# Cross attentions with their score halves in three banks and a third bank of maxima, and the third attention's keys split over two stage heads

### What is the reference?

```python
x = x + L0_xattn(layernorm(x), ctx, ...)   # 16 heads of 16, RMS-normed q and k, two kinds of keys
                                           # (257 image rows, 1344 text rows), one softmax each, summed
x = x + L0_ffn(...)                        # has a causal self attention of its own
x = x + L1_xattn(...)                      # a decayed sum over the context, one vector
x = x + L1_ffn(...)                        # 64 experts of 64, top 8, and a shared one
x = x + L2_xattn(layernorm(x), mask, ctx)  # 32 heads of 8: masked self attention with rope, plus
                                           # tanh(gate) * softmax(q k_ctx) v_ctx over all 1601 rows
x = x + L2_ffn(...)
x = x + L3_xattn(layernorm(x), ctx)        # linear attention:
#   k, v = split(ctx @ Wkv.T);  k = where(k > 0, k + 1, exp(k))
#   kv_summary = einsum('bhsd,bhse->bhde', k, v);  k_sum = k.sum(-2)
#   attn = q @ kv_summary / (q @ k_sum + 1e-6), gated, @ Wo.T
x = x + L3_ffn(...)
```

### Which lines change?

It does six things. (1) The scores of a tile are made in two halves of 512 columns, which go round three banks (0, 1, 2), with an exponential for each half; the maxima may use a third bank (4, 5, 3), and a tile's passes are dealt in three portions. (2) The copy of the values out of bank 6 (`evacuate`) goes from VectorE to ScalarE. (3) In layer 0 the maxima of both kinds of keys go through one chain of four operations, where each kind had its own four. (4) Of the 13 key tiles of x3 the first 9 stay in the head of f1; the others go to the head of x2, between its own steps, through banks 3 and 6. (5) Their weights are loaded later, to the place of the queries of f0, and the tile buffers lie elsewhere. (6) The last masked sums go from the f1 stage into the self attention of x2, and the fourth query stack of x2 goes to bank 4.

```diff
+        MAX_BANKS = (4, 5, 3)
         def max_bank(cx, count):
-            return bank((EARLY_BANKS if count < cx.early_total else (4, 5))[count % 2])
+            if count < cx.early_total:
+                return bank(EARLY_BANKS[count % 2])
+            return bank(MAX_BANKS[(count - cx.early_total) % 3])
...
-                    nc.tensor.wait_ge(mx_free, self.w.up(mx_free))
+                    late = self.count >= cx.early_total
+                    nc.tensor.wait_ge(mx_free, self.w.up(mx_free) - (1 if late else 0))
...
-            def scores(g, kt):
+            def scores(g, kt, half):
...
-                for s in range(4):
-                    col = s * 256
-                    nh = cx.hg // 4
-                    ins = nc.tensor.matmul(PS[:n, 2 * (e % 2) + col // 512, col % 512:col % 512 + 256],
+                if half and e:
+                    nc.tensor.wait_ge(p_ready, w.same(p_ready, 1))
+                nh = cx.hg // 4
+                for s in (2 * half, 2 * half + 1):
+                    ins = nc.tensor.matmul(bank((2 * e + half) % 3)[:n, s % 2 * 256:s % 2 * 256 + 256],
...
             def values(g, kt):
-                nc.tensor.wait_ge(p_ready, w.up(p_ready))
+                nc.tensor.wait_ge(p_ready, w.up(p_ready, 2))
...
-                    scores(g, kt)
+                    scores(g, kt, 0)
+                    max_passes(cx.plan[kt] // 3)
+                    scores(g, kt, 1)
                     max_passes(cx.plan[kt] // 2)
...
-                    max_passes(cx.plan[kt] - cx.plan[kt] // 2)
+                    max_passes(cx.plan[kt] - cx.plan[kt] // 2 - cx.plan[kt] // 3)
...
         att_act:
-                    nc.scalar.wait_ge(st_full, w.up(st_full))
                     nc.scalar.wait_ge(pv_done, w.up(pv_done))
-                    nc.scalar.activation(cx.p[e % 2][:n, :], PS[:n, 2 * (e % 2):2 * (e % 2) + 2, :].rearrange("p a b -> p (a b)"),
-                                         ACT.Exp).then_inc(p_ready, 1)
+                    for half in range(2):
+                        nc.scalar.wait_ge(st_full, w.up(st_full))
+                        nc.scalar.activation(cx.p[e % 2][:n, half * 512:half * 512 + 512], bank((2 * e + half) % 3)[:n, :],
+                                             ACT.Exp).then_inc(p_ready, 1)
+                    if kt == 0 and g:
+                        evacuate(g - 1, 1)
...
         MaxReduces.maxima:
-                for t in range(ty):
-                    link(w, nc.vector.tensor_copy(QNm[:, :, :, t, 0], cx.nm[:, :, :, t]))
-                    link(w, nc.vector.tensor_tensor(cx.nr[:, :, :, t], cx.nm[:, :, :, t], QNm[:, :, :, t, 0], ALU.subtract))
-                    link(w, nc.vector.tensor_copy(QNm[:, :, :, t, 1], cx.nr[:, :, :, t]))
-                    last = nc.vector.tensor_tensor(QNm[:, :, :, t, 2], cx.nr[:, :, :, t], QNm[:, :, :, t, 1], ALU.subtract)
...
+                link(w, nc.vector.tensor_copy(QNm[:, :, :, :, 0], cx.nm))
+                link(w, nc.vector.tensor_tensor(cx.nr, cx.nm, QNm[:, :, :, :, 0], ALU.subtract))
+                link(w, nc.vector.tensor_copy(QNm[:, :, :, :, 1], cx.nr))
+                nc.vector.tensor_tensor(QNm[:, :, :, :, 2], cx.nr, QNm[:, :, :, :, 1], ALU.subtract).then_inc(qn_ready, 1)
...
         att_dve:
-                    if kt == 1 and g:
-                        evacuate(g - 1)
...
         x2_pe:
+            x3_keys_pe(HERE, HERE + 1)
             nc.tensor.wait_ge(phase_end, w.up(phase_end))
...
-            key_stacks_pe(w, x2s)
+            x3_keys_pe(HERE + 1, HERE + 2)
+            key_stacks_pe(w, x2s, [0])
+            x3_keys_pe(HERE + 2, HERE + 3)
+            key_stacks_pe(w, x2s, [1])
+            x3_keys_pe(HERE + 3, HERE + 4)
+            nc.tensor.wait_ge(kt_free[0], w.same(kt_free[0], 1))
             nc.tensor.wait_ge(qn_ready, w.up(qn_ready))
             q_stacks_pe(w, x2)
-            self_pe(w, x2s)
+            x3_keys_pe(HERE + 4, len(CTX_TILES) + 2)
+            self_pe(w, x2s, lambda: nc.tensor.wait_ge(sum_sb, w.same(sum_sb, 1)))
...
+        HERE = 9
-        X3_PE = (3, 4, 5, 15)
-        X3_ACT = (0, 3, 5, 13)
+        X3_PE = (3, 4, 5, HERE)
+        X3_ACT = (0, 3, 5, HERE)
+        def kv_bank(t):
+            return bank(KV_BANKS[t % 3] if t < HERE else (3, 6)[t % 2])
...
         x3_keys_pe:
-                        nc.tensor.wait_ge(feat_ready, t - 2)
+                        nc.tensor.wait_ge(feat_ready, t - 2 if t < HERE + 2 else t - 1)
```

More of the change, by code:

```diff
@@ L412, in q_stack_act, with self_keys_act @@
             nc.scalar.sem_inc(tr_free, 1)
-        def self_keys_act(w, sx, kn_of):
+        def self_keys_act(w, sx, kn_of, side=None):
             nc.scalar.wait_ge(kn_ready, w.up(kn_ready, 2))
@@ L418, in self_keys_act @@
                 split_k_act(w, kn_of(t), sx.KNv[t], P, sx.H, sx.e)
+            if side:
+                side(0)
             for t in range(2):
                 key_stack_out(w, act_copy, sx, t, 0)
+                if side:
+                    side(t + 1)
             w.skip(kt_full[1], 2)
@@ L679, in att_pe, with att_act, evacuate @@
             out_transposes(cx.quads - 1)
-        def att_act(w, cx):
+        def att_act(w, cx, over=None):
             nt = len(cx.tiles)
+            def evacuate(g, more):
+                off = 0 if cx.kinds == 2 else (g % 2) * 256
+                nc.scalar.wait_ge(pv_done, w.same(pv_done, more))
+                nc.scalar.activation(cx.pvs[:, off:off + 256 * cx.kinds], bank(6)[:, off:off + 256 * cx.kinds],
+                                     ACT.Copy).then_inc(pvs_ready, 1)
             q_stack_act(w, cx, cx.QTm[0], qt_ready)
@@ L696, in att_act @@
                         q_stack_act(w, cx, cx.QTm[(g + 1) % 2], qt_ready)
+            evacuate(cx.quads - 1, 2)
+            if over:
+                nc.scalar.sem_inc(over, 1)
             skip_tr(w)
@@ L727, in maxima, with att_dve @@
                     link(w, nc.vector.tensor_reduce(cx.nm[:, :, :, 0], cx.mpart[:, :, :, :], AX.X, ALU.max, negate=True))
-                for t in range(ty):
-                    link(w, nc.vector.tensor_copy(QNm[:, :, :, t, 0], cx.nm[:, :, :, t]))
-                    link(w, nc.vector.tensor_tensor(cx.nr[:, :, :, t], cx.nm[:, :, :, t], QNm[:, :, :, t, 0], ALU.subtract))
-                    link(w, nc.vector.tensor_copy(QNm[:, :, :, t, 1], cx.nr[:, :, :, t]))
-                    last = nc.vector.tensor_tensor(QNm[:, :, :, t, 2], cx.nr[:, :, :, t], QNm[:, :, :, t, 1], ALU.subtract)
-                    if t < ty - 1:
-                        link(w, last)
-                last.then_inc(qn_ready, 1)
+                link(w, nc.vector.tensor_copy(QNm[:, :, :, :, 0], cx.nm))
+                link(w, nc.vector.tensor_tensor(cx.nr, cx.nm, QNm[:, :, :, :, 0], ALU.subtract))
+                link(w, nc.vector.tensor_copy(QNm[:, :, :, :, 1], cx.nr))
+                nc.vector.tensor_tensor(QNm[:, :, :, :, 2], cx.nr, QNm[:, :, :, :, 1], ALU.subtract).then_inc(qn_ready, 1)
                 skip_tr(w)
-        def att_dve(w, cx, finish, mx, late=None, over=None):
+        def att_dve(w, cx, finish, mx, late=None):
             nt, ns, ty = len(cx.tiles), len(cx.spans), cx.kinds
             reduces = mx.reduces
[L743 to L746, removed]
             def outputs(g):
@@ L764, in att_dve @@
                         late()
-            evacuate(cx.quads - 1)
-            if over:
-                nc.vector.sem_inc(over, 1)
             outputs(cx.quads - 1)
@@ L792, in __init__, with self_pe @@
                 self.QNv = self.QN.rearrange("p i s (g c) -> p i (s g) c", c=wdt)
-        def self_pe(w, sx):
+        def self_pe(w, sx, sums_out=None):
             copied = w.same(pt_ready)
@@ L851, in self_pe @@
                     values((u - 6) // 4)
+                if sums_out and u == 8:
+                    sums_out()
                 if u % 4 == 0 and u >= 8:
@@ L875, in self_act, with self_dve @@
             w.skip(spv_done, 2)
-        def self_dve(w, sx, mask, finish):
+        def self_dve(w, sx, mask, finish, sums=None):
             def masked(u):
@@ L892, in self_dve @@
                     masked(u)
+                if sums and u == 3:
+                    sums()
                 if u >= 7 and u % 4 == 3:
@@ L1087, in build @@
         f0_w = qkvo_w
+        f0_Z_at = a.at
         f0_Z, f0_x1, f0_h = (a.cut([2, D]) for _ in range(3))
         f0_xT, f0_HT = a.cut([2, S]), a.cut([2, S])
+        f0_q_at = a.at
         f0_q, f0_k = a.cut([2, D]), a.cut([2, D])
+        f0_aT_at = a.at
         f0_aT = a.cut([2, S])
@@ L1099, in build @@
         f0_inter = a.cut([8, S])
-        x3_kv = a.cut([2, 512])
         assert a.at <= x0.rest_at
-        a = Arena(x3_keys_at)
-        x3_ke, x3_kr, x3_km = ([a.cut([D]) for _ in range(KEY_BUFS)] for _ in range(3))
-        x3_vm = [a.cut([2, P + 1]) for _ in range(KEY_BUFS)]
+        x3_kv = arena[:, f0_q_at:f0_q_at + 1024].rearrange("p (c n) -> p c n", c=2)
         a = Arena(x0_after)
```

(53 more changed lines are left out.)

### Where does the old version spend its time?

One profiled execution on the slowest core, in us unless ns is written; L12 is line 12 of the kernel. 1 busy time (PEld: TensorE's weight loads), 2 busy tenths in 40 slices (PEclk: granted clock), 3 DMA queues, 4 the chain that ended last, 5 costly groups with the idle time before them and its releaser, 6 DMA issues.

```text
span 701.3 us, 10956 instructions; the slowest of 8 cores (693.1 to 701.3 us)
## 1 busy us (share of the span) xinstructions
PE 577.3 (82%) x4296; PEld 371.5 (53%) x4296; DVE 386.0 (55%) x1059; ACT 323.4 (46%) x542; POOL 75.8 (11%) x106
## 2 busy tenths in 40 slices
PE   2588689988856789889999997689879999967698
PEld 1244334433335556645888885455434555555597
DVE  2778877875636732251433335875787888133512
ACT  1477636556713832164111113596644665843331
POOL 5122100000000000047700000001110000000031
PEclk9999869999956779989999998699996999979699
DMA  8800000000031000110355552000016000075000
GB/s 255 274 29 1 1 0 1 2 1 2 1 135 80 1 0 1 56 58 0 93 153 165 151 167 76 0 2 1 1 30 241 1 2 2 2 213 226 1 1 8
DMA packets 14180, 42.71 MB, mean 61 GB/s; under 512 B 2592, under 2 KB 3360, under 8 KB 13232
## 3 DMA queue, kind: packets, MB, share of 16 engines
q1 hardware_dynamic: 14128, 42.01, 18.8%
HBM read 41.87 MB, written 0.13 MB: 60 GB/s over the span
## 4 chain that ended last, share of the span: by engine, by line
PE 64%; DVE 22%; ACT 9%; issue 3%; DMA 1%; POOL 1%; DVEq 0%; SPq 0%; ACTq 0%; POOLq 0%
PE PS L638 8%; DVE arena L710 7%; PE PS L607 7%; PE PS L482 5%; PE PS L622 5%; PE PS L1392 4%; PE PS L1395 4%; PE PS L1401 4%; PE PS L335 4%; PE PS L1430 3%; PE PS L1451 3%; PE PS L1856 2%; PE PS L1434 2%; DVE arena L507 2%; ACT arena L869 1%
## 5 line engine op out<-in xcount | busy, mean ns | idle before, releaser
L710 DVE TENSOR_REDUCE arena<-PS 128x1 f32<-128x401 f32 (+2 forms) x256 | 137.9, 571 | 29.4 <-PE PS L607 25.7
L691 ACT ACTIVATE arena<-PS 128x1024 f32<-128x1024 f32 (+2 forms) x108 | 110.5, 1024 | 61.3 <-PE PS L622 60.0
L607 PE MATMUL PS<-arena 128*128 128x401 bf16 (+2 forms) x256 | 84.8, 365 | 24.0 <-DVE arena L710 21.1
L638 PE MATMUL PS<-arena 128*9 128x128 f32 (+4 forms) x1280 | 68.4, 316 | 4.1 <-DVE arena L746 2.6
L510 ACT ACTIVATE arena<-PS 128x1024 bf16<-128x1024 bf16 (+4 forms) x51 | 45.1, 887 | 50.4 <-PE PS L498 26.2
L622 PE MATMUL PS<-arena 128*128 128x256 bf16 (+1 forms) x432 | 67.6, 280 | 0.0
L607 PEld LDWEIGHTS PS<-arena 128*128 128x128 bf16 x256 | 24.0, 99 | 75.8 <-DVE arena L710 60.3
L622 PEld LDWEIGHTS PS<-arena 128*128 128x128 bf16 (+1 forms) x432 | 40.5, 100 | 20.9 <-issue 12.2
L1503 ACT ACTIVATE arena<-PS 128x256 f32<-128x256 f32 x33 | 12.7, 386 | 75.8 <-PE PS L1392 75.8
L1660 DVE TENSOR_TENSOR arena<-arena,PS 128x256 f32<-128x256 f32 x33 | 13.9, 422 | 58.3 <-PE PS L1396 58.3
L498 PEld LDWEIGHTS PS<-identb,arena 128*128 128x128 bf16 (+3 forms) x496 | 31.8, 105 | 22.5 <-issue 14.1
(11 more groups left out here) (313 smaller groups left out, 955.2 us busy)
## 6 DMA issues: line engine op xcount, KB each, us to landing
ring<-in_chunks_f SPq DMA_DIRECT2D x38, 416.0 KB, 3.7
arena<-in_chunks_f SPq DMA_DIRECT2D x20, 416.0 KB, 12.9
arena<-in_chunks_f SPq DMA_DIRECT2D x13, 288.0 KB, 6.9
arena<-in_mlp_f SPq DMA_DIRECT2D x1, 2048.0 KB, 11.4
ctxT<-in_ctxT SPq DMA_DIRECT2D x1, 1601.0 KB, 18.3
arena<-in_w_x SPq DMA_DIRECT2D x1, 1536.0 KB, 11.8
arena<-in_v_x SPq DMA_DIRECT2D x1, 1152.0 KB, 12.7
qkvo_w<-in_w_f SPq DMA_DIRECT2D x1, 1024.0 KB, 19.0
```

Of the source, the lines that this page charges most:

```text
L607: nc.tensor.matmul(max_bank(cx, self.count)[:, 0:m], cx.QT[:, head, i * P:(i + 1) * P], cx.kT[:, head * 16 // cx.H, k0:k0 + m], start=True ...
L638: ins = nc.tensor.matmul(bank(6)[32 * at:32 * at + cx.e + 1, off + u * W:off + (u + 1) * W], cx.V[:n, kt, cx.hg * g + h, :], cx.p[e % 2][: ...
L691: nc.scalar.activation(cx.p[e % 2][:n, :], PS[:n, 2 * (e % 2):2 * (e % 2) + 2, :].rearrange("p a b -> p (a b)"), ACT.Exp).then_inc(p_ready, 1)
L710: nc.vector.tensor_reduce(cx.mpart[:, i, h, c:c + 1], max_bank(cx, self.count)[:, 0:m], AX.X, ALU.max).then_inc(mx_free, 1)
```

### How long did it take before?

| what | value |
|---|---|
| median of 3 runs | 704.08 us |
| the profiled execution: its own time | 703.04 us |
| the profiled core's span (core 5, the slowest) | 701.3 us |
| TensorE busy | 577.3 us, 82% |
| VectorE busy | 386.0 us, 55% |
| ScalarE busy | 323.4 us, 46% |
| GpSimd busy | 75.8 us, 11% |
| chain that ended last: TensorE, VectorE, ScalarE | 64%, 22%, 9% |
| TensorE busy: scores, values, passes for maxima | L622 67.6 us, L638 68.4 us, L607 84.8 us |
| reductions of maxima, L710 (VectorE) | 256 of 571 ns, 137.9 us |
| exponentials, L691 (ScalarE) | 108 of 1024 ns, 110.5 us |

### What was expected?

The prediction took TensorE to bound steady attention groups and the key-tile chain to set the second FFN's head. From 704.1 us it took 4 (tiles) and 7 (attentions) and added 1.5 (exponentials): 694.6 us, range 687 to 702.

### What happened to the run time?

New time over old: 0.955, so faster.

The kernel after takes 672.6 us where the kernel before takes 704.1 us: a ratio of 0.955, 95% interval 0.9527 to 0.9574, or 31.5 us less. The prediction was 694.6 us, range 687 to 702: the direction was right, the size far too small. (Some executions of each of these kernels run at a lower clock on a part of the chip and take longer; all times here are of undisturbed executions.)

What follows compares the result with a forecast made beforehand.

Steps and rivals of the forecast that it cites:

- TensorE bounds a steady group ... three times 2.7 plus three times 1.3 us, 12 us: 7 us gained: Attentions of layers 0 and 2: TensorE's idle time in steady groups of heads is 12 us, of which 7 us are gained.
- A third bank, four fewer linked operations and the copy moved should take more than half: Attentions: these three edits remove more than half of TensorE's 12 us idle time, 7 us gained.
- The exponentials in halves, charged with 1.5 us: Last group of heads of each attention: ScalarE near its limit, 27 steps at up to 0.18 us, charged 1.5 us.
- Four key tiles out of the head of f1, 8.7 us gained: Head of the second FFN: four of 13 tiles leave the chain, each 2.16 us, 8.7 us gained.
- About 4 us are given back before the first self scores: Layer 2 head: moved tiles and sums add 11.2 us, TensorE's idle 7.2 us absorbs part, about 4 us lost.
- the key tiles: Tile move from f1 head to layer 2 head: 8.7 us gained, about 4 given back, masked sums 0.5; net gain 4 us.

### Why was the prediction right in its direction and wrong in its size?

**Main cause.** The third bank for the passes that give the maxima is the largest single part of the 31.5 us. With this bank alone taken back the two attentions and the keys between them take 10.5 us more (2.9 in layer 0, 6.3 in layer 2, 1.3 in the keys of layer 2), and in a group of layer 2 the reductions on VectorE hold 5.2 us of the chain again, where the changed kernel has 1.2. With two banks TensorE cannot start a pass before VectorE has reduced the pass two back, at 0.57 us each, and TensorE's own order puts the scores behind that pass. Next comes the move of the four key tiles: with all 13 tiles made in the head of f1 again the stages around them take 8.7 us more. The shorter chain of small operations gives 2.2 us in layer 0, and the copy on ScalarE 1.2 and 0.9 us in the attentions. In all the attentions fell from 93.0 to 84.8 us and from 83.4 to 75.5 us. The parts tried singly leave 1.9 us of layer 0 and 0.7 us of layer 2; of these 0.7 us in both together are the score halves. In a steady group of layer 0 nothing is left: it fell from 26.1 to 23.3 us, 2.8 us, of which the bank gives 1.2, the chain 0.87 and the copy 0.7. The rest lies in the first group of layer 0, which fell from 24.9 to 21.7 us on core 2 and runs in part at a lower clock in both kernels (0.83 and 0.85); what shortened it beyond the parts above was not tried (the passes are also dealt in three portions). Each part was measured by taking it back out of the changed kernel; what it would give alone in the kernel before was not run.

**"TensorE bounds a steady group ... three times 2.7 plus three times 1.3 us, 12 us: 7 us gained".** This is the step that failed: the term for the attentions was sized as TensorE's idle time, span minus busy time of a group, and halved. Measured were 16.1 us, with the cost of the exponentials in it, where the prediction had 7 less 1.5. In layer 2 the windows showed 1.3 us of idle time in 24.7 (and 1.3 to 1.7 in the 23.0 us of a group), and a group became 2.5 us shorter. Busy time of TensorE is no floor: for the same matmuls it was 21.4 to 21.7 us in a group before and 20.0 to 20.3 us after. In the timeline a pass is recorded with 0.34 us, but the matmul behind it starts 0.18 us after it where nothing holds it up, so each wait adds the end of a record that would else be overlapped. The Trainium skill, "Perfetto Trace Analysis", section "Identifying the Most-Contended Engine", says that the matmul busy share does not tell how close the engine is to its limit, since matmuls are pipelined; these two traces agree. The chain of waits pointed at the reductions: in a group of layer 2 it gave them 27.0% of 23.0 us, 6.2 us, and in a group of layer 0 17.9% of 26.1 us, 4.7 us. But it is too large as a measure of the gain: with the third bank these fell to 1.2 and 1.3 us, and the groups became only 2.5 and 2.8 us shorter, as TensorE's own work took the place on the chain. So the gain lay between the two readings, and only the kernel with two banks gives the bank's part: 2.2 us in the second group of layer 2, 1.2 us in a group of layer 0.

**"A third bank, four fewer linked operations and the copy moved should take more than half" of the idle time.** The halving was caution without a row behind it. In layer 0 they took all that the idle time held: 2.7 us of idle time, and the group 2.8 us shorter, with 0.4 us of idle time left. In layer 2 they took about twice the idle time.

**The exponentials in halves, charged with 1.5 us.** Nothing was given back. Two of 512 columns take 1.05 to 1.09 us together where one of 1024 took 1.02, as they overlap. ScalarE paces the last group, with a pair of halves every 1.10 us, but whole ones came every 1.10 to 1.18 us there. From its query stack to the end of its last exponential the last group takes 20.3 us before and 20.2 after in layer 0, and 17.8 and 17.7 us in layer 2.

**Four key tiles out of the head of f1, 8.7 us gained.** Right, and a little small: 10.1 us, since the end of the tile loop also became shorter (6.8 to 5.1 us on core 5). Not foreseen was that the expert loop then takes 91.0 us on six cores, where the kernel before has 89.5 to 91.0 (median 89.9) and the kernel with all tiles back in the head of f1 89.4 on seven cores. On core 2 TensorE now idles 2.36 us ahead of the loop, and the windows show a granted clock of 0.72 over the 6 us that hold its start, where the kernel before had 1.00; the loop's first matmuls take 1.33 and 1.92 us for four instead of 1.03.

**"About 4 us are given back before the first self scores".** The second step that failed: 0.5 us were, by the median of the cores. The sum of added work (11.2 us) less idle time (7.2 us) took the stage's own matmuls as fixed, and counted three gaps alone. On core 5 TensorE's busy time in this head rose by 4.9 us only, from 14.16 to 19.05, and its idle time fell from 10.0 to 4.6 us. The stage's own matmuls had run at a mean granted clock of 0.72, a mix of the levels of 2.4 and 1.2 GHz; with the gaps filled it rose to 0.93 to 1.00 and they became shorter (transposes 1.09 to 0.63 us, self scores 1.46 to 0.83 us). With all key tiles back in f1 and four useless products of 1.9 us in the same gaps, the head took 22.1 us where it took 24.2 us without them. The Trainium skill, "TensorE: Matmul & The Clock Gate", section "Part 1: The HAM clock gate", has it that "the default state is throttled, and activity releases the throttle"; the run with the useless products agrees.

**The whole time.** The stages account for 27.7 us (median span 695.2 to 667.5 us). Of the other 3.8 us, 2.8 us come from the slowest core, which was 6.1 us above the median span in the profiled execution before and is 3.3 us above it in the one after; the rest is that the profiled execution before was 1.1 us under the median of its runs. The forecast has no term for those 3.8 us. Of the 22.0 us by which the forecast was off, 10.6 are the attentions (16.1 us against 5.5), 4.5 the key tiles (10.1 us less 1.1 in the expert loop and 0.5 in the head of x2, against 4), and 1.4 the keys of layer 2, which the prediction left out and which the third bank shortened.

### What carries over to other kernels?

Where one engine produces into a few banks and another drains them, do not take the producer's idle time for the most that can be gained: here a third bank was worth 10.5 us although TensorE seemed about 90% busy and more. The drain's share of the chain within one steady period tells where the loss is, and is itself too large as its size (6.2 us of chain, 2.5 us gained in a group). A bank can be bought from another ring by halving what it holds: here the halves cost nothing, and were 0.7 us faster than whole scores. And before charging work that is moved into idle gaps of TensorE, look at the granted clock of that stretch: below 1.00, the filled gaps may pay for the work.

### What did the runs show of the hardware that was not expected?

Work that is thrown away can make a stretch faster: four products of 1.9 us added to the head of x2, 2.1 us gained there, on every one of eight cores.

The same instructions in the same order take different times on different cores, by the clock. The stretch from the self scores of f0 to the first key product of x3 takes 60.9 us on core 2 and 64.9 us on core 5 in the same execution of the kernel after. The idle gaps of TensorE just before are nearly the same on both (0.30 to 0.58 us). The windows on core 2:

```profile
241.00:245.00 4.00, 2.77 (x31) 1.97 (x27) 1.78 (x7) 0.60 (x1) 0.00 (x0) 1.00 0.11 33
245.00:250.00 5.00, 4.53 (x20) 2.74 (x20) 0.00 (x0) 1.01 (x3) 0.00 (x0) 1.00 0.19 79
```

and on core 5:

```profile
237.00:245.00 8.00, 6.00 (x54) 3.76 (x47) 3.48 (x17) 3.91 (x11) 0.00 (x0) 0.75 0.00 0
245.00:250.00 5.00, 4.31 (x13) 3.38 (x14) 0.85 (x4) 0.60 (x1) 0.00 (x0) 0.50 0.32 105
```

On core 5 the clock falls to 0.50 (1.2 GHz) and eight matmuls take 3.78 us where core 2 needs 1.99. The metric is the slowest of eight cores, so any core that falls there can set the time. Over all the kernels here the length of f0 goes with its mean granted clock: 60.8 us at 0.936, 62.7 at 0.918, 63.6 at 0.888 and 64.9 at 0.860; f2 with f3 takes 71.5 to 74.2 us at 0.824 to 0.882. How many cores fall differs between kernels though no edit touches f0: with two banks of maxima all eight stay at 60.8 or 60.9 us, with whole scores as well seven of eight take 63.6 or 63.7. What decides it is not shown. That is most of why these two kernels, whose attentions differ by 0.7 us, differ by 8 us in the whole, and why the stages, not the totals, were compared here.
